# Two attention stages of a decoder kernel: float32 scores from 32-row quadrants in place of three-part bf16 splits

## The chip, the core and the metric

The kernel runs on one core of a Trainium2 chip. The metric is the device time of one execution in microseconds (us), lower is better.

## What is computed

Two post-norm decoder layers over 8 sequences of 128 tokens with 128 features. The reference, cut to what matters here (both self-attentions have 16 heads with 8 features for each query and key):

```python
# layer 0: differential attention with rotary embedding
qkv = jnp.einsum('bnc,dc->bnd', x, W_qkv).reshape(B, N, 6, H, hd).transpose(2, 0, 3, 1, 4)
q = jnp.concatenate((qkv[0], qkv[1]), axis=-1); k = ...; v = ...
q = q * cos + rotate_half(q) * sin;  k = k * cos + rotate_half(k) * sin
q1, q2 = jnp.split(q, 2, axis=-1);  k1, k2 = jnp.split(k, 2, axis=-1)
probs = softmax(q1 @ k1.T * scale) - lam * softmax(q2 @ k2.T * scale)
x = _layernorm(x + (probs @ v) @ W_proj.T)
x = _layernorm(x + cross_attention_1_head(x, ctx))
x = _layernorm(x + moe_top1_8_experts(x))
# layer 1: causal attention, 16 heads of 8
score = jnp.where(causal, q @ k.T, -jnp.inf)
x = _layernorm(x + (softmax(score / sqrt(8)) @ v) @ Wout + bout)
x = _layernorm(x + cross_attention_16_heads_of_64(x, ctx))
x = _layernorm(x + moe_top4_of_16_experts(x))
```

## The kernel before

Each engine has one hand-written program, and semaphores order them. The stages stand one after the other. The attention of layer 0 is called A (16 heads, each with two score matrices for 8 sequences, so 16 tiles of 128x128). The attention of layer 1 is called D: two of its heads form a pair, so there are 8 pairs with 16 tiles each, and a causal mask. "Head" below means a head of A or a pair of D.

**Splits.** A float32 value is cut into three bf16 parts (high, middle, low). VectorE (DVE) multiplies queries and keys with the rotary tables (`rotary`, L1391), GpSimd (POOL) adds the two products (L452), ScalarE (ACT) rounds to a part (`part_hi`, `part_mid`, L1050, L1055), and DVE takes the rest (`rest_part`, `low_part`, L1401, L1406). SyncE (SP) stores the parts in a tensor in HBM, `stackA` or `stackD` (`keep`, L335): 12 stores of 256 KB for A, 6 for D. When all are kept, it loads for each head a stack of 72 rows (3x3 parts of 8 features) of keys and of queries (`load_stacks`, L340), four DMAs with 576 KB in all, four heads ahead, in a ring of 8 buffers.

**One head.** TensorE (PE) computes scores S in four groups g of four tiles (`scores`, L588: stationary queries, moving keys, 72 rows, bf16), each group in one PSUM bank, two banks in turn. DVE takes each group's row maximum, negated (L1326). POOL splits the maxima into three bf16 parts (`split_maxima`, L464), PE transposes them (`head_maxima`, L615), ACT copies them out, and SP moves them as rows 72 to 74 under the head's queries (`move_maxima`, L349). PE then computes the scores again, transposed and with the maximum subtracted, from 75 rows (`scores_t`, L601, called T below), ACT takes the exponential, PE multiplies with the values (`head_values`, L623; four sequences go to four 32-column parts of the array in turn), ACT copies the result, PE transposes it (`head_token`, L638), and DVE divides by the sum (`finish_a`, `finish_d`). In D each group begins with a bf16 matmul of 512 columns that writes the causal mask (L594, L607).

**Order.** It is written out by hand in `heads` (L647): step n computes T of head n, S of heads n+2 and n+3, the maxima of n+1, and values and token of n-1. Between stages `keep_busy` (L583) issues matmuls whose result is not used: 26 ahead of A (L751), 40 ahead of D (L861).

## Time and profile before

| | us |
|---|---|
| median of 3 runs | 562.6 |
| the three runs | 560.61, 589.82, 562.6 |
| the profiled execution | 549.89 |
| its span, first to last instruction | 548.1 |

The profile is of one execution. Of the 548.1 us, A's heads stand from 38.7 to some 118 us, D's from 224.5 to some 275 us. The mean granted TensorE clock was 0.942 of 2.4 GHz. A float32 matmul shows as two records of the weight load and two of the matmul.

### The profile page before, as it was taken

Reading aid. Unit: us, or ns where it says so; the run is one execution under the profiler, and the core shown is the slowest. Engines: PE = TensorE matmul, PEld = TensorE weight load, DVE = VectorE, ACT = ScalarE, POOL = GpSimd, SP = SyncE. Lnnn points to the kernel's source line nnn. Section 1 sums busy time; section 2 is a strip of 40 time slices with the busy share of each in tenths; the row PEclk is TensorE's granted clock in tenths of the full one; section 3 lists DMA queues with packets and bytes.
Section 4 is the critical chain, followed back from the end, with each engine's and each line's share of the span. In section 5 each row is a group of like instructions: output and inputs, shape, how many; then the busy total and the mean of one; then the engine's idle time right before and its main releaser. Section 6 shows DMA issues by size and latency. Waiting matters only on the chain.

```text
span 548.1 us, 11138 instructions
## 1 busy us (share of the span) xinstructions
PE 479.6 (88%) x4127; PEld 347.5 (63%) x4128; DVE 287.5 (52%) x690; ACT 235.7 (43%) x418; POOL 122.7 (22%) x233
## 2 busy tenths in 40 slices
PE   8567999987689988599967999999998999999994
PEld 3425777765538964367644777777785677777773
DVE  2945577717764255455265866666612343333336
ACT  1632567761313403045623666666631624444440
POOL 4722344523100123022141522222201000000001
PEclk9975699999869999799998999999999999999997
DMA  8566355140400003741010000010000101111111
GB/s 225 175 207 160 100 153 153 53 156 0 155 0 2 1 1 115 178 129 48 27 39 12 13 14 13 12 51 1 0 3 0 31 19 40 38 38 38 38 29 38
DMA packets 23130, 34.37 MB, mean 63 GB/s; under 512 B 7681, under 2 KB 15825, under 8 KB 22833
## 3 DMA queue, kind: packets, MB, share of 16 engines
q1 hardware_dynamic: 23088, 33.81, 21.0%
q8 instruction: 28, 0.46, 0.3%
q14 instruction: 14, 0.11, 0.1%
HBM read 28.26 MB, written 5.24 MB: 61 GB/s over the span
## 4 chain that ended last, share of the span: by engine, by line
PE 68%; DVE 15%; DMA 8%; ACT 4%; issue 2%; POOL 1%; SPq 1%; POOLq 0%; DVEq 0%; ACTq 0%
PE ps L1000 10%; PE ps L983 10%; PE ps L899 5%; PE ps L632 4%; PE ps L610 4%; PE ps L597 4%; PE ps L872 3%; PE ps L971 3%; PE ps L880 2%; PE ps L888 2%; DMA stq<-mT 2%; PE ps L807 2%; DMA arena<-mT 2%; PE ps L644 2%; PE ps L841 2%
## 5 line engine op out<-in xcount | busy, mean ns | idle before, releaser
L1326 DVE TENSOR_REDUCE negm<-ps 128x4 f32<-128x512 f32 x96 | 63.7, 687 | 52.1 <-PE ps L597 50.7
L1653 DVE SCALAR_TENSOR_TENSOR racc<-ps,sm,racc 128x128 f32<-128x128 f32 x128 | 36.0, 344 | 63.1 <-PE ps L1000 63.0
L1048 ACT ACTIVATE arena<-ps,w1a 128x512 f32<-128x512 f32 x64 | 43.4, 687 | 59.0 <-PE ps L983 57.8
L1048 ACT ACTIVATE probs<-ps 128x512 f32<-128x512 f32 (+1 forms) x100 | 56.4, 592 | 21.5 <-PE ps L610 20.6
L1000 PEld LDWEIGHTS ps<-w1a,arena 128*128 128x128 f32 x512 | 59.4, 192 | 7.2 <-issue 6.2
L1000 PE MATMUL ps<-w1a,arena 128*128 128x128 f32 x512 | 59.8, 275 | 0.8 <-DVE racc L1644 0.8
L983 PE MATMUL ps<-xT,w1a 128*128 128x512 f32 x128 | 57.9, 594 | 1.4 <-ACT xT L1048 1.4
L1048 ACT ACTIVATE arena<-ps 128x512 f32<-128x512 f32 (+4 forms) x62 | 35.1, 574 | 42.9 <-PE ps L807 15.5
L565 POOL TENSOR_TENSOR probs<-probs,rzE 128x480 f32<-128x480 f32 x32 | 30.6, 986 | 76.0 <-DVE rzE L1591 76.0
L586 PE MATMUL ps<-onesb 128*128 128x512 bf16 x134 | 36.0, 425 | 9.2 <-ACT vall L1048 6.2
L517 POOL TENSOR_SCALAR rstd<-mv 128x4 f32<-128x4 f32 x12 | 2.7, 227 | 182.8 <-DVE mv L1372 182.8
L983 PEld LDWEIGHTS ps<-xT,w1a 128*128 128x128 f32 x128 | 23.0, 190 | 24.4 <-issue 22.2
L899 PEld LDWEIGHTS ps<-arena 128*128 128x128 f32 x256 | 30.4, 192 | 7.8 <-ACT arena L1048 4.2
L899 PE MATMUL ps<-arena 128*128 128x120 f32 x256 | 33.2, 278 | 1.6 <-ACT arena L1048 0.8
L632 PE MATMUL ps<-probs,vs 128*32 128x128 f32 x768 | 31.4, 290 | 0.7 <-issue 0.7
L1578 DVE TENSOR_REDUCE negm<-ps 128x4 f32<-128x480 f32 x32 | 20.9, 654 | 20.8 <-PE ps L899 20.7
L586 PEld LDWEIGHTS ps<-onesb 128*128 128x128 bf16 x134 | 14.0, 107 | 25.8 <-ACT vall L1048 6.4
L1048 ACT ACTIVATE xT<-ps 128x512 f32<-128x512 f32 x10 | 6.0, 597 | 47.3 <-PE ps L713 47.3
L1048 ACT ACTIVATE probs<-probs 128x480 f32<-128x480 f32 x34 | 19.7, 600 | 12.2 <-DVE probs L1580 7.9
L1048 ACT ACTIVATE outT<-ps 128x512 f32<-128x512 f32 x24 | 14.3, 597 | 20.5 <-PE ps L632 20.5
L632 PEld LDWEIGHTS ps<-probs,vs 128*32 128x32 f32 x768 | 19.3, 113 | 5.0 <-issue 1.5
L1048 ACT ACTIVATE mT<-ps 48x128 bf16<-48x128 f32 x24 | 6.5, 270 | 35.6 <-PE ps L620 35.2
(198 smaller groups left out, 857.3 us busy)
## 6 DMA issues: line engine op xcount, KB each, us to landing
stackA<-arena SPq DMA_DIRECT2D x12, 256.0 KB, 2.8
arena<-stackA SPq DMA_DIRECT2D x24, 96.0 KB
arena<-stackA SPq DMA_DIRECT2D x8, 288.0 KB
w1a<-in_w1a SPq DMA_DIRECT2D x1, 2048.0 KB, 7.6
w2a<-in_w2a SPq DMA_DIRECT2D x1, 2048.0 KB, 7.7
w1a<-in_w1b SPq DMA_DIRECT2D x16, 128.0 KB, 2.0
w1a<-in_w2b SPq DMA_DIRECT2D x16, 128.0 KB, 2.1
stackD<-arena SPq DMA_DIRECT2D x6, 256.0 KB
```

The lines of the kernel that those rows point to most:

```text
L565: nc.gpsimd.tensor_tensor(weights, weights, along(rzE[:, slot, 4 * g:4 * g + 4], L), ALU.mult).then_inc(e_norm, 1)
L586: mm(bank(at), onesb[:], fill, start=True, stop=True)
L597: last = mm(o[:, k * P:(k + 1) * P], queries_of[slot][0:ROWS, c, b * P:(b + 1) * P], keys_of[slot][0:ROWS, c, b * P:(b + 1) * P], start=no ...
L610: last = mm(o[:, k * P:(k + 1) * P], keys_of[slot][0:MROW + PARTS, c, b * P:(b + 1) * P], queries_of[slot][0:MROW + PARTS, c, b * P:(b + 1 ...
L632: last = mm(bank(BANK_O + slot % 2)[32 * (b % 4):32 * (b % 4) + 32, col:col + P], vs[:, slot % 2, c if pair else 0, b, :], probs[:, slot % ...
L899: last = mm(bank(BANK_S + g % 2)[:, k * L:(k + 1) * L], qz[:, slot, b, j, :], kE[:, slot, b * L:(b + 1) * L], start=True, stop=True)
L983: mm(bank(BANK_S + u), w1s[:, slot, f * P:(f + 1) * P], xT[:, half * HALF:(half + 1) * HALF], start=True, stop=True).then_inc(g_up, 1)
L1000: last = mm(bank(banks + half)[:, k * P:(k + 1) * P], hid1[:, slot, f, b * P:(b + 1) * P], w2s[:, slot, f, :], start=f == 0, stop=f == F1 - 1)
L1048: return nc.scalar.activation(o, i, f, **kw)
L1326: nc.vector.tensor_reduce(negm[:, slot % 2, 4 * g:4 * g + 4], tiles(bank(BANK_S + g % 2), 4, P), AX.X, ALU.max, negate=True).then_inc(a.ma ...
L1578: nc.vector.tensor_reduce(negm[:, slot, 4 * g:4 * g + 4], s, AX.X, ALU.max).then_inc(e_max, 1)
L1653: last = stt(racc[:, b, :], bank(banks + half)[:, k * P:(k + 1) * P], sm[:, 11, bass.ds(b * E1 + e, 1)], racc[:, b, :], ALU.mult, ALU.add)
```

## The change

Queries, keys and maxima stay float32, in both attentions.

- No splits. For A, POOL still adds the products of the queries (two additions), DVE adds those of the keys itself (`sum_keys`). SP stores four float32 tensors of 512 KB for A and two for D, and once, ahead of them, a row of ones for every head and a tail (256 KB and 184 KB).
- A head's 16 tiles lie in four quadrants: rows 32g to 32g+7 of the buffers hold the 8 features for the 4 tiles of group g, row 32g+8 the ones (keys) or the maxima (queries). A head is loaded by two DMAs of 128 rows x 512 float32, 512 KB in all; most of the 32 rows of a quadrant belong to other heads and aren't used.
- `both_scores` computes two groups of S and two groups of T together, one tile of each in turn, so that four consecutive matmuls stand on the four quadrants (8 or 9 rows deep). In D it writes its four masks first.
- S and T each have a ring of three PSUM banks; values and maxima/token have one bank each.
- POOL's `split_maxima` goes. PE transposes the float32 maxima directly.
- The order in a step: S and T, token of n-2, first half of the values of n-1, S and T, second half of the values, maxima of n+2.
- `keep_busy` ahead of A falls from 26 to 6, ahead of D from 40 to 18. POOL's memsets of ones go.

```diff
-ROWS = PARTS * PARTS * HD
-MROW = ROWS
+QUAD = 32
+MROW = HD
-LOADS = PARTS + 1
+LOADS = 2
+RING_S, RING_T, BANK_V, BANK_M = (0, 1, 2), (3, 4, 5), 6, 7
...
+            def load_stacks(a, h, slot):
+                for t, tile in enumerate((queries_of[slot], keys_of[slot])):
+                    sp.dma_start(tile, bass.AP(stacks, (t * NH + h) * HEAD, [[HALF, 4], [ROW, QUAD], [1, HALF]])
+                                 ).then_inc(a.stack[h % FLIGHT], 16)
...
+            for t, done in enumerate((A.full, A.keys)):
+                for c in range(2):
+                    sp.wait_ge(done, c + 1)
+                    sp.dma_start(bass.AP(stacks, t * NH * HEAD + c * T, [[HEAD, NH], [ROW, HD], [1, T]]),
+                                 rope[:, 2 * (2 * t + c), :]).then_inc(A.kept, 16)
+            sp.wait_ge(A.kept, 16 * 6)
+            heads(A, NH)
...
+            def both_scores(a, scored, turned, causal):
+                cells = []
+                if scored is not None:
+                    n, g0 = scored
+                    if 4 * n + g0 >= 2:
+                        pe.wait_ge(a.max, 4 * n + g0 - 1)
+                    for g in (g0, g0 + 1):
+                        cells.append((bank(RING_S[(4 * n + g) % 3]), queries_of[n % RING], keys_of[n % RING], g, HD, causS, a.s))
+                if turned is not None:
+                    n, g0 = turned
+                    if 4 * n + g0 >= 2:
+                        pe.wait_ge(a.exp, 4 * n + g0 - 1)
+                    for g in (g0, g0 + 1):
+                        cells.insert(2 * (g - g0), (bank(RING_T[(4 * n + g) % 3]), keys_of[n % RING], queries_of[n % RING], g,
+                                                    HD + 1, causT, a.st))
+                if causal:
+                    for o, _, _, _, _, mask, _ in cells:
+                        mm(tiles(o, 4, P), identb[:], over(mask[:], 4), start=True, stop=False)
                 for k in range(4):
+                    cols = slice(k * P, (k + 1) * P)
+                    for o, left, right, g, depth, _, done in cells:
+                        rows = slice(QUAD * g, QUAD * g + depth)
+                        last = mm(o[:, cols], left[rows, cols], right[rows, cols], start=not causal, stop=not causal or k == 3)
+                        if k == 3:
+                            last.then_inc(done, 1)
...
+                nc.tensor.transpose(maxima_bank, negm[:, n % 2, :], ident).then_inc(a.mt, 1)
...
-            keep_busy(26, BANK_M0)
+            keep_busy(6, BANK_M0)
...
-            keep_busy(40, BANK_M0)
+            keep_busy(18, BANK_M0)
...
+            def sum_keys(n):
+                dch.wait()
+                dve.wait_ge(A.mul, n + 1)
+                tt(rope[:, 2 * n, :], rope[:, 2 * n, :], rope[:, 2 * n + 1, :], ALU.subtract if n == 2 else ALU.add
+                   ).then_inc(A.keys, 1)
...
             rotate(2)
-            rest_part(A, 0)
+            sum_keys(2)
             rotate(3)
...
+            sum_keys(3)
```

On PE, one step in the middle of A. Before, one head's cycle reads (L610 is T, L597 is S, L620 the maxima, L632 the values, L644 the token; `w1a`, `arena` and the like are buffers of the ring):

```order
L610 MATMUL ps<-w1a 128x128 x8
L597 MATMUL ps<-arena 128x128 x4
L620 MATMUL ps<-identb,mparts 48x128
L632 MATMUL ps<-probs,vs 32x128 x8
L597 MATMUL ps<-arena 128x128 x4
L632 MATMUL ps<-probs,vs 32x128 x8
L610 MATMUL ps<-w1a 128x128 x8
L597 MATMUL ps<-arena 128x128 x8
L644 MATMUL ps<-con,outT 128x128 x4
```

And the same place of the change (L563 is a tile of S or T, L598 the token, L585 the values, L574 the maxima):

```order
L563 MATMUL ps<-w1a 128x128 x16
L598 MATMUL ps<-con,outT 128x128 x4
L585 MATMUL ps<-probs,vs 32x128 x8
L563 MATMUL ps<-w1a 128x128 x16
L585 MATMUL ps<-probs,vs 32x128 x8
L574 MATMUL ps<-con,negm 16x128
```

Five runs of scores became two with 16 tiles each, half S and half T; the token moved from the end of the cycle between the first scores and the values, and is now of the head before.

On PE in D, one step of the change (L558 is a mask, full depth in bf16):

```order
L558 MATMUL ps<-causT,identb 128x512
L558 MATMUL ps<-causS,identb 128x512
L558 MATMUL ps<-causT,identb 128x512
L558 MATMUL ps<-causS,identb 128x512
L563 MATMUL ps<-w1a 128x128 x16
L598 MATMUL ps<-con,outT 128x128 x4
L585 MATMUL ps<-probs,vs 32x128 x8
L558 MATMUL ps<-causT,identb 128x512
L558 MATMUL ps<-causS,identb 128x512
L558 MATMUL ps<-causT,identb 128x512
L558 MATMUL ps<-causS,identb 128x512
```

The eight masks of a head, each ahead of its own group before, now stand as two blocks of four ahead of the scores.

On SP's queue ahead of A, before (after the loads of the inputs; L338 stores parts, L344 and L346 load a head, L352 moves maxima):

```order
L338 DMA stackA<-arena 128x1024 x3
L344 DMA stk<-stackA 24x2048 x3
L346 DMA stq<-stackA 72x1x2048
L344 DMA stk<-stackA 24x2048 x3
L346 DMA stq<-stackA 72x1x2048
```

And with the change, from the ones on (L349, L350 ones and tail, L354 the four stores, L327 loads of four heads, L333 the maxima):

```order
L349 DMA stacks<-probs 32x4x512
L350 DMA stacks<-probs 92x512
L354 DMA stacks<-arena 16x8x1024 x4
L327 DMA near<-stacks 128x1x512 x8
L333 DMA near<-mT 4x4x128
```

Twelve stores became six, and the four loads of a head two.

## Rows read from the trace of the kernel before

**Rows 1.** The page, part 1 (busy us, share, instructions) and part 2 (granted clock).

```profile
PE 479.6 (88%) x4127; PEld 347.5 (63%) x4128; DVE 287.5 (52%) x690; ACT 235.7 (43%) x418; POOL 122.7 (22%) x233
...
PEclk9975699999869999799998999999999999999997
```

**Rows 2.** Windows of stages: start:end, length, busy us (records) by engine, PEclk, DMA share, GB/s.

```profile
0.00:38.70 38.70, 26.28 (x87) 12.79 (x88) 21.35 (x21) 14.76 (x22) 20.17 (x17) 0.91 0.67 203
38.70:64.00 25.30, 20.45 (x198) 15.49 (x199) 13.84 (x22) 7.42 (x16) 5.54 (x23) 0.53 0.54 141
53.90:64.00 10.10, 10.10 (x113) 7.55 (x113) 4.73 (x8) 4.12 (x9) 2.45 (x9) 0.50 0.35 108
64.00:118.00 54.00, 51.32 (x905) 39.28 (x902) 36.91 (x72) 39.48 (x81) 25.41 (x87) 1.00 0.37 110
233.40:275.00 41.60, 40.02 (x568) 28.00 (x569) 18.95 (x39) 23.42 (x47) 7.40 (x33) 1.00 0.24 65
```

**Rows 3.** Timeline ahead of A: start, length, engine, line, instruction, [idle before <-releaser].

```profile
10.05 6.88 DVE L1395 TENSOR_TENSOR arena<-ps,con 128x1024 f32<-128x1024 f32 x6 [9.17 <-PE ps L728]
...
16.02 15.08 SPq L338 DMA_DIRECT2D stackA<-arena  x12
...
32.96 1.12 SPq L344 DMA_DIRECT2D stk<-stackA  x3
...
38.72 0.61 PE L597 MATMUL ps<-stk,stq 72*128 72x128 bf16 x8 [0.98 <-DMA stq<-stackA]
...
43.23 0.30 PE L620 MATMUL ps<-identb,mparts 128*48 128x128 bf16 x1 [0.47 <-POOL mparts L476]
...
48.06 1.03 PE L610 MATMUL ps<-stq,stk 75*128 75x128 bf16 x8 [0.83 <-DMA stq<-mT]
```

**Rows 4.** Timeline of PE, one head of A.

```profile
85.63 0.68 PE L610 MATMUL ps<-stq,stk 75*128 75x128 bf16 x8
...
86.46 0.24 PE L620 MATMUL ps<-identb,mparts 128*48 128x128 bf16 x1
...
86.63 0.64 PE L632 MATMUL ps<-probs,vs 128*32 128x128 f32 x16
...
87.21 0.40 PE L597 MATMUL ps<-w1a 72*128 72x128 bf16 x4
...
87.53 0.64 PE L632 MATMUL ps<-probs,vs 128*32 128x128 f32 x16
...
89.55 0.72 PE L610 MATMUL ps<-stq,stk 75*128 75x128 bf16 x8
```

**Rows 5.** Chain of waits, pieces in order of time: start, length, what (records).

```profile
268.92 0.22 PE ps L607
269.14 0.23 PE ps L610 x4
269.37 1.01 PE ps L632 x32
...
398.93 1.92 PE ps L922 x32
...
448.82 3.57 PE ps L1000 x32
```

**Rows 6.** Timeline of DVE, the same head of A.

```profile
85.03 1.29 DVE L1326 TENSOR_REDUCE negm<-ps 128x4 f32<-128x512 f32 x2 [0.66 <-PE ps L597]
...
86.52 0.42 DVE L1354 TENSOR_TENSOR ot<-ps,rz 128x256 f32<-128x256 f32 x1
```

**Rows 7.** Timeline ahead of D, DVE, SP and PE.

```profile
206.75 1.28 DVE L1543 TENSOR_SCALAR arena<-ps,bqkD 128x1024 f32<-128x1024 f32 x1 [0.36 <-PE ps L853]
...
218.92 1.14 SPq L344 DMA_DIRECT2D stk<-stackD  x3
...
233.36 0.39 PE L607 MATMUL ps<-causT,identb 128*128 128x512 bf16 x1 [0.36 <-DMA stq<-mT]
```

**Rows 8.** Timeline of PE, the same place in two neighbouring heads of D.

```profile
244.88 0.65 PE L632 MATMUL ps<-probs,vs 128*32 128x128 f32 x16
...
250.39 0.64 PE L632 MATMUL ps<-probs,vs 128*32 128x128 f32 x16
```

More of the change, by code:

```diff
@@ L382, in _ @@
             load(w2a[:], d["w2a"], ld_f)
-            for p in range(PARTS):
-                for t in range(2):
-                    keep(D, t, p, bass.AP(
-                        stackD, p * HD * ROW, [[HEAD, PAIRS], [T, 2 * HD], [1, T]]) if t == 0 else bass.AP(
-                        stackD, PAIRS * HEAD + p * ROW, [[PARTS * ROW, PAIRS * HD], [T, 2], [1, T]]))
-            heads(D, PAIRS, stackD)
+            for t in range(2):
+                sp.wait_ge(D.full, t + 1)
+                sp.dma_start(bass.AP(stacks, t * NH * HEAD, [[HEAD, PAIRS], [T, 2 * HD], [1, T]]),
+                             rope[:, 2 * t, :]).then_inc(D.kept, 16)
+            sp.wait_ge(D.kept, 16 * 2)
+            heads(D, PAIRS)
             def weights(pair, slot):
@@ L551, in _ @@
             rsqrt(3, 1)
-            pool.wait_ge(D.lo, 2)
-            pool.wait_ge(D.kept, 16 * 6)
+            pool.wait_ge(D.kept, 16 * 2)
             pool.wait_ge(ln_rstd, 8)
@@ L675, in heads, with loaded @@
-                for h in range(2):
-                    pe.wait_ge(a.stack[h], (a.turns + 1) * 16 * LOADS)
-                    for g in range(4):
-                        scores(a, h, h, g, causal)
-                        if h == 1 and g == 1:
-                            head_maxima(a, 0, 0)
-                pe.wait_ge(a.stack[2], (a.turns + 1) * 16 * LOADS)
-                scores(a, 2, 2, 0, causal)
-                scores(a, 2, 2, 1, causal)
-                for n in range(count + 1):
-                    step(n, n % RING)
+                def loaded(n):
+                    pe.wait_ge(a.stack[n % FLIGHT], (a.turns + n // FLIGHT + 1) * 16 * LOADS)
@@ L687, in finish @@
+                for n in range(-3, count + 2):
+                    step(n)
             def finish(a, chunks, w):
@@ L1048, in fn, with exponentials @@
                 return nc.scalar.activation(o, i, f, **kw)
-            def part_hi(a, n, src):
-                act.wait_ge(a.full, n + 1)
-                fn(part[:, n, 0, :], src, ACT.Copy).then_inc(a.hi, 1)
-            def part_mid(a, n, src):
-                act.wait_ge(a.rest, n + 1)
-                fn(part[:, n, 1, :], src, ACT.Copy).then_inc(a.mid, 1)
             def heads(a, count):
-                def exponentials(n, slot, g):
+                def exponentials(n, g):
                     act.wait_ge(a.st, 4 * n + g + 1)
-                    if g == 0 and not early(n, 2):
+                    if g == 0 and n >= 2:
@@ L1093, in heads, with step @@
-                copy_maxima(0, 0)
-                for n in range(count + 1):
-                    step(n, n % RING)
+                    fn(outT[:], bank(BANK_V), ACT.Copy).then_inc(a.ot, 1)
+                def step(n):
+                    if 0 <= n < count:
+                        for g in range(3):
+                            exponentials(n, g)
+                    if 0 <= n - 1 < count:
+                        copy_outputs(n - 1)
+                    if n + 2 < count:
+                        copy_maxima(n + 2)
+                    if 0 <= n < count:
+                        exponentials(n, 3)
@@ L1097, in finish @@
+                for n in range(-2, count + 1):
+                    step(n)
             def finish(a, chunks):
```

310 lines of the change are left out of this document (92 added, 218 removed).

## The prediction

> **What bounds the kernel now.** I read the page first [rows 1]: TensorE (PE) is busy for 88% of the span, every other engine for about half or less. So a microsecond is won where PE waits or works less, and nowhere else. Then I cut the span into stages with the windows [rows 2]. Ahead of A (0 to 38.7 us) PE is busy for 26.3 us, and much of that is matmuls without use. In the middle of A (64 to 118) it is busy for 51.3 of 54.0 us at clock 1.00, in D's heads for 40.0 of 41.6. Between them lie the first heads of A: 38.7 to 64 has a mean clock of 0.53, and from 53.9 to 64 PE is busy without a gap at 0.50, the lower of its two levels (1.2 of 2.4 GHz). Other stages aren't touched by the change. Third came the timelines ahead of A and of D [rows 3, 7]: there DVE, POOL and ACT make bf16 parts, the DMAs store them, and PE waits. Last, one head of A and one of D on PE [rows 4, 8], to price what is added.
>
> **Ahead of A: what goes.** Before, DVE starts the rotary products at 10.05; six of its eight take 6.88 us, so one takes 1.15. The last store of a part is issued at 31.1 (16.02 + 15.08), the first load of a head at 32.96, the first scores stand at 38.72, and the first T, from which on whole heads are made, at 48.06 [rows 3]. After: DVE makes six products (16.9), adds the third tensor (some 1.2, as the products take, 18.1), makes two more (20.4) and adds (21.6). POOL's two sums for the queries lie beside that. SP issues the last store at 21.7 in place of 31.1. The six stores carry 2.44 MB from about 15.7 on; at the 203 GB/s that the stage has on average [rows 2] they would end at 27.7, at 300 at 24. Before, it took 1.9 us from the last store's issue to the first load [rows 3]; the stores are now twice as large each, so I take 3.5: first load at 25.2. From the first load to the first scores it was 5.8 us; there are now two DMAs in place of four and 128 rows in place of 24 and 72, so I take 4.4: first scores at 29.6, against 38.7. From there to T it was 9.3 us, of which 4.8 lie between the maxima (43.23) and T, because the loads of four heads stand ahead of the maxima in the queues. Later the same move takes less. I take 7.6, because the first scores now run on two quadrants alone, which is slower (below), and the move behind emptier queues is faster: T at 37.2. That is 11 us less. If the queues don't empty sooner, it is 6; if all is at its fastest, 13.
>
> **Ahead of D: what goes.** The second tensor is ready at 208.0 (206.75 + 1.28), the first load is issued at 218.92, and T starts at 233.36 [rows 7]. The two 512 KB stores can be issued at 206.5 and 208.1; with 3.5 us for the last, loads start at 211.6, 7.3 earlier. The rest is 14.4 us before. The masks are the same, and the same gains and losses as in A apply: I take 13.9. So 8 us, bounds 5 and 10. `keep_busy` falls from 40 to 18, and these lie beside the waiting: no term of their own, but the clock may be lower when the heads start, as it already was in A before [rows 2].
>
> **The heads: what is added.** S and T of a head were 32 bf16 matmuls. Four of them take 0.22 to 0.23 us [rows 5], so 32 take 1.8. Now they are 32 float32 matmuls, 64 records. This trace has no matmul on a quarter of the rows. It has float32 matmuls in three forms [rows 5]: full (L1000), 32 records in 3.57, 0.112 each; on two halves of the columns (L922), 32 in 1.92, 0.060; on four quarters of the columns (L632), 32 in 1.01. Sixteen of the last take 0.58 (86.63 to 87.21) [rows 4], so sixteen more take 0.43, which is 0.027 each, and the change of form behind them 0.15. The rate follows the number of parts. Rows in quarters may do as columns in quarters do (64 x 0.027 = 1.7 us, no cost) or not overlap at all (64 x 0.112 = 7.2, 5.4 more in each of 24 heads, 130 in all). I take the near end, because four independent parts overlap fully in L632, and keep both.
>
> The quarter of columns has a quarter of the weight columns to load too, so L632 does not say which of the two was shared. The Trainium skill ("TensorE: Matmul & The Clock Gate", section "LDWEIGHTS") says that a weight load takes the time of its columns however few rows it has. A score tile has all 128, so by that rule the gain of L632 need not carry over, unless loads of several quadrants run together, which the skill ("TensorEngine Tiling (Array Packing)", "Key Properties") says that they do. No row here shows which; the sum by the first alone would be the slow rival's.
>
> Changes of form: S to values costs 0.32 where its four matmuls take 0.22 (87.21 to 87.53) [rows 4], so 0.10 in, 0.15 out. Before a head of A had two such pairs, 0.5 us. By the order above it now has three (scores, token, values, scores, values, maxima): 0.25 more. The same page of tiling says that a change of mode drains the engine; the trace agrees with these 0.10 and 0.15. A head of A took 3.92 (85.63 to 89.55) [rows 4]. It contains some waiting (part of it for the maxima's DMA) that the two steps of lead now cover, so I take 4.0. DVE is not late: four maxima at 0.65 and 0.7 for the division make 3.3 [rows 6]. But two groups of S now end together, and the next block waits for one maximum after both, which keeps the period from falling under 3.9. Thirteen heads cost 1 us. The last three have only T, on two quadrants: by L922's 0.060 its 32 records take 1.9 against 0.9, of which waits in that tail hide half: 1.5. A: 2.5 in all.
>
> A pair of D takes 5.51 (244.88 to 250.39), with eight masks at 0.22 [rows 5, 8]. PE is all that counts there. The masks now stand ahead of quadrant scores, so four pairs of changes in place of two: 0.5 more, less 0.1 on the scores: 5.9. Five pairs: 2; the last three, 0.8 each: 2.4. D: 4.5.
>
> **Sum.** -11 + 2.5 - 8 + 4.5 = -12, to be set against 549.9, the profiled execution's own time (span 548.1 and 1.8 around it): 538. The median of the runs is 562.6, 12.7 above that execution, so runs differ by as much as the change is worth. The same difference from the median gives 550.6, and I forecast 550. In all of this, A's first three heads run at half clock as before. What POOL is spared (maxima in three parts) and the ones cost nothing: they lie ahead of nothing late.
>
> **Rivals.** *Weight loads in turn (slower).* Place: both blocks of scores in each step. If each record of a quadrant needs what a full one needs, 24 x 5.4 = 130: 680. If only two quadrants overlap (0.060), 64 x 0.060 = 3.8, 2.1 more per head, 50 in all: 600. It decides from about 0.035 us per record, where 24 heads x 64 x 0.008 = 12 eats the gain. For it: nothing here has 128 columns of float32 weights at less than 0.11. Against: L632.
>
> *The lower clock stays (slower).* Place: A's heads, perhaps D's. PE was busy for 10 us on end and still had 0.50 [rows 2]. If quadrant matmuls 8 rows deep don't bring the clock up, a head of A takes some 2.9 more (its 3.2 us of matmuls double, less waits), for 13 heads 38: 588; D's pairs another 8 x 4.7 = 38: 626. It pays back the gain from the fifth such head on. Against: values, token and masks are still there.
>
> *Nothing won ahead of the heads.* The DMAs were at 0.67 of their time ahead of A [rows 2]. If 2.4 MB of stores and 2 MB of loads bound the start, A wins 5 and D 4 and the heads give back 7: about 561.
>
> **How the numbers follow.** Forecast 0.55 (own range 538 to 558), loads in turn 0.14 at 680 and 0.08 at 600, lower clock 0.13, nothing won 0.10. Less than 2% (11.3 us) either way counts as no change, about what a measurement of this kernel can tell. Faster takes 0.40 of the forecast's 0.55 and 0.03 of the last case: 0.43. No change: 0.15, 0.05 and 0.02 of a clock that comes up late: 0.22. Slower: 0.35. The range leaves out 680 and little else: 535 to 627.
>
> **What would show it.** The first T of A near 37 and of D near 225; score records at about 0.03 us at clock 1.00; a head of A in 3.9 to 4.1 and a pair of D in 5.8 to 6.0. It is wrong if score records stand above 0.035, if PEclk in A's middle is 0.5, or if the first loads still start after 28.

## The result, and the profile after

The changed kernel takes 632.25 us in the median of 10 runs (630.83 to 641.96), the kernel before 562.89 on the same chip (10 runs, 557.47 to 591.67). The ratio is 1.128, with a 95% interval of 1.124 to 1.133: slower by 12.8%, where 550 was forecast, and 5 us above the upper end of the range. Every time given for a kernel is the median of all its runs, while a ratio and its interval compare only the fast runs of the two kernels, so that it is not the quotient of the two medians. The kernel before varies by some 30 us from run to run, and its time goes with its mean granted clock: 0.940 in its fastest run beside e15_rows_warm (552.0 us), 0.867 in its slowest (584.7). The changed one varies by 11 us, at a mean clock of 0.807 to 0.828 in every run.

The page of the changed kernel (profiled execution 629.69 us, span 627.9), parts 1 and 2, beside [rows 1]:

```profile
PE 549.8 (88%) x4853; PEld 399.4 (64%) x4854; DVE 272.5 (43%) x679; ACT 223.6 (36%) x406; POOL 84.1 (13%) x131
...
PEclk9955555555688699955599979999999998999998
...
DMA  8522222200303000122110100000100000111110
```

DVE, ACT and POOL are spared 66 us between them, as meant. PE has 70 us more. A slice is 15.7 us: from 31 us to 157, nearly the whole of A, the granted clock is at half (1.2 of 2.4 GHz); before, it stood at 1.00 from 64 us on [rows 2]. The windows of the stages (columns as in rows 2):

```profile
0.00:34.00 34.00, 19.79 (x67) 10.41 (x68) 12.22 (x14) 7.19 (x14) 7.55 (x15) 0.93 0.64 206
34.00:49.76 15.76, 11.01 (x82) 9.17 (x82) 6.44 (x10) 0.53 (x2) 0.00 (x0) 0.50 0.27 102
49.76:167.00 117.24, 115.16 (x1498) 87.36 (x1498) 43.21 (x82) 45.62 (x93) 16.06 (x42) 0.50 0.17 60
...
277.40:350.00 72.60, 66.56 (x832) 40.94 (x832) 23.53 (x44) 22.32 (x47) 1.77 (x6) 0.76 0.16 57
```

The third row is the result in one line: PE works 115 of 117 us, and the clock is 0.50 throughout.

A's start and end, in the timelines of SP and PE (start, length, engine, line, instruction, what ended the idle time ahead of it), beside [rows 3]:

```profile
16.64 4.71 SPq L354 DMA_DIRECT2D stacks<-arena  x4
26.22 12.01 SPq L327 DMA_DIRECT2D near<-stacks  x8
...
34.02 2.08 PE L563 MATMUL ps<-near 8*128 8x128 f32 x16 [9.58 <-DMA near<-stacks]
36.92 2.08 PE L563 MATMUL ps<-near 8*128 8x128 f32 x16 [0.82 <-DVE negm L1241]
...
49.76 0.60 PE L563 MATMUL ps<-near 9*128 9x128 f32 x4 [1.73 <-DMA near<-mT]
...
170.26 1.24 PE L538 MATMUL ps<-onesb 128*128 128x512 bf16 x5
```

The last store is issued at 21.4 (16.64 + 4.71), 9.7 us earlier than before, and the first load at 26.2, 6.7 earlier. Yet the first T comes at 49.8, 1.7 us later than before. What was won ahead of the loads is lost in them. The same ahead of D, beside [rows 7]:

```profile
256.55 3.69 PE L795 MATMUL ps<-xT,wqkD 128*128 128x512 f32 x8
...
277.45 1.01 PE L558 MATMUL ps<-causS,identb 128*128 128x512 bf16 x2 [11.55 <-DMA near<-stacks]
...
296.76 0.58 PE L558 MATMUL ps<-causT,identb 128*128 128x512 bf16 x1 [0.56 <-DVE negm L1241]
...
353.02 1.24 PE L538 MATMUL ps<-onesb 128*128 128x512 bf16 x5
```

The same ends and starts in the kernel before (the first T of A stands at 48.06 in rows 3, the first T of D at 233.36 in rows 7):

```profile
118.53 1.24 PE L586 MATMUL ps<-onesb 128*128 128x512 bf16 x5
...
203.01 3.69 PE L853 MATMUL ps<-xT,wqkD 128*128 128x512 f32 x8
...
274.43 1.24 PE L586 MATMUL ps<-onesb 128*128 128x512 bf16 x5
```

The ledger of the 79.8 us between the two spans: start of A +1.7; A from the first T to its end 70.5 to 120.5, +50.0; the stages between 84.5 to 86.3, +1.8; start of D (from the projection on PE to the first T) 30.4 to 40.2, +9.9; D from the first T to its end 41.1 to 56.3, +15.2; the rest +1.2.

Now a block of scores (two groups of S and two of T, 16 tiles, 32 records) at each clock. In A at half clock (block ahead of the values) and in D at full clock (between masks and token):

```profile
104.23 0.42 PE L563 MATMUL ps<-w1a 9*128 9x128 f32 x1
104.24 0.42 PE L563 MATMUL ps<-near 8*128 8x128 f32 x1
104.24 0.42 PE L563 MATMUL ps<-w1a 9*128 9x128 f32 x1
104.25 0.42 PE L563 MATMUL ps<-near 8*128 8x128 f32 x1
104.44 0.42 PE L563 MATMUL ps<-w1a 9*128 9x128 f32 x1
```

```profile
315.76 0.37 PE L563 MATMUL ps<-near 9*128 9x128 f32 x1
...
316.31 0.27 PE L563 MATMUL ps<-near 9*128 9x128 f32 x1
...
316.42 0.27 PE L563 MATMUL ps<-near 9*128 9x128 f32 x1
...
316.87 0.66 PE L598 MATMUL ps<-con,outT 128*128 128x128 f32 x4
```

Four records, one for each quadrant, start within 0.02 us of each other, and the next four 0.21 us later at half clock, 0.11 at full clock: 0.0275 us a record at full clock. The block of 32 takes 1.11 us (315.76 to 316.87) with the changes of form on both sides of it. A head of A takes 7.43 us (token at 101.16, the next at 108.58), where it took 3.92 [rows 4].

So two things must be explained: a clock that doesn't come up, and loads that take back the start.

### The profile page after: what moved, and what is told of

Its sections match the earlier page's. It is cut to its first block, busy times and chain, and to the rows that moved or that the text cites. A ratio compares the mean times of both kernels' runs of the same rounds, so it can differ in the third digit from the quotient of the medians.

```text
span 627.9 us, 12334 instructions
## 1 busy us (share of the span) xinstructions
PE 549.8 (88%) x4853; PEld 399.4 (64%) x4854; DVE 272.5 (43%) x679; ACT 223.6 (36%) x406; POOL 84.1 (13%) x131
## 4 chain that ended last, share of the span: by engine, by line
PE 76%; DVE 12%; DMA 6%; ACT 3%; issue 2%; POOL 1%; SPq 0%; POOLq 0%; DVEq 0%; ACTq 0%
PE ps L563 16%; PE ps L942 9%; PE ps L925 9%; PE ps L585 7%; PE ps L841 4%; PE ps L558 4%; PE ps L598 3%; PE ps L814 2%; PE ps L913 2%; DMA near<-stacks 2%; PE ps L822 2%; DMA stacks<-arena 2%; PE ps L830 2%; PE ps L749 2%; PE ps L783 2%
## 5 line engine op out<-in xcount | busy, mean ns | idle before, releaser
L1241 DVE TENSOR_REDUCE negm<-ps 128x4 f32<-128x512 f32 x96 | 61.8, 686 | 126.9 <-PE ps L563 126.9
L563 PE MATMUL ps<-near 8*128 8x128 f32 (+1 forms) x768 | 76.7, 420 | 15.7 <-DMA near<-stacks 9.6
L563 PEld LDWEIGHTS ps<-near 8*128 8x128 f32 (+1 forms) x768 | 65.9, 309 | 31.2 <-issue 25.4
L563 PE MATMUL ps<-w1a 8*128 8x128 f32 (+1 forms) x768 | 69.4, 385 | 0.0
L942 PEld LDWEIGHTS ps<-w1a,arena 128*128 128x128 f32 x512 | 61.0, 196 | 7.2 <-issue 6.2
L563 PEld LDWEIGHTS ps<-w1a 8*128 8x128 f32 (+1 forms) x768 | 59.2, 277 | 8.4 <-issue 8.4
L585 PE MATMUL ps<-probs,vs 128*32 128x128 f32 x768 | 44.9, 377 | 0.0
L841 PEld LDWEIGHTS ps<-arena 128*128 128x128 f32 x256 | 30.4, 192 | 7.4 <-ACT arena L990 3.8
L585 PEld LDWEIGHTS ps<-probs,vs 128*32 128x32 f32 x768 | 25.6, 144 | 11.9 <-issue 10.0
L990 ACT ACTIVATE mT<-ps 16x128 f32<-16x128 f32 x24 | 6.1, 253 | 62.6 <-PE ps L574 62.6
L538 PE MATMUL ps<-onesb 128*128 128x512 bf16 x92 | 25.5, 428 | 3.0 <-DVE sm L1413 2.1
```

Of the source, the lines that this page charges most:

```text
L538: mm(bank(at), onesb[:], fill, start=True, stop=True)
L563: last = mm(o[:, cols], left[rows, cols], right[rows, cols], start=not causal, stop=not causal or k == 3)
L585: last = mm(bank(BANK_V)[32 * (b % 4):32 * (b % 4) + 32, col:col + P], vs[:, n % 2, c if pair else 0, b, :], probs[:, n % 2, c * B + b, :] ...
L841: last = mm(bank(BANK_S + g % 2)[:, k * L:(k + 1) * L], qz[:, slot, b, j, :], kE[:, slot, b * L:(b + 1) * L], start=True, stop=True)
L942: last = mm(bank(banks + half)[:, k * P:(k + 1) * P], hid1[:, slot, f, b * P:(b + 1) * P], w2s[:, slot, f, :], start=f == 0, stop=f == F1 - 1)
L990: return nc.scalar.activation(o, i, f, **kw)
```

## The experiments

All times are medians; "before" is the kernel before, run beside each experiment on the same chip. I began with three theories of A's clock: *entry* (the clock falls while PE waits for the first loads, and stays where it fell), *content* (score matmuls on 8 or 9 of the 32 rows of each quadrant don't hold the clock up), and *cut* (too few fillers).

**e1_warm: fillers up to the first scores.**

```diff
-            keep_busy(6, BANK_M0)
+            keep_busy(60, BANK_M0)
...
-            keep_busy(18, BANK_M0)
+            keep_busy(74, BANK_M0)
```

> The change with keep_busy ahead of A raised from 6 to 60 and ahead of D from 18 to 74, so that PE has no gap before the first scores. Theory 'entry': the clock stays low in A only because the heads start cold after a gap of 9.6 us; once they start at 2.4 GHz they keep it. Then A's middle stands at PEclk 1.00, a head of A takes about 4.3 to 5.2 us instead of 7.43, and the run takes about 570 us. Rival 'content': quadrant matmuls of 8 or 9 rows keep the clock at 1.2 GHz, whatever stood ahead; then the clock falls again within the first heads of A and the run stays within 10 us of 632.

632.5 us, ratio 1.143 (1.131 to 1.154). The windows of A:

```profile
24.00:39.00 15.00, 14.15 (x78) 6.82 (x78) 1.25 (x4) 0.64 (x2) 0.00 (x0) 1.00 0.32 125
39.00:42.00 3.00, 2.14 (x24) 1.88 (x24) 1.63 (x3) 0.00 (x0) 0.00 (x0) 0.58 0.26 100
...
60.00:160.00 100.00, 100.00 (x1321) 75.49 (x1318) 38.67 (x75) 38.99 (x81) 15.15 (x40) 0.50 0.16 56
```

PE enters A at full clock and loses it within some microseconds of scores, and then works 100 of 100 us at 0.50. Entry falls as the cause, and with 60 and 74 fillers in place, too few fillers do not explain it either.

**e4_cut: the kernel before with the changed kernel's fillers.**

```diff
-            keep_busy(26, BANK_M0)
+            keep_busy(6, BANK_M0)
...
-            keep_busy(40, BANK_M0)
+            keep_busy(18, BANK_M0)
```

> The kernel before with only the keep_busy ahead of A cut from 26 to 6 and ahead of D from 40 to 18. Theory 'content': the bf16 scores lift the clock by themselves, and the run stays within 10 us of 563. Rival 'cut': the missing filler is what holds the clock down in the change; then A's middle falls to 0.50, its heads to 6.8 us, and the run takes about 600 us.

571.5 us, its runs from 551.7 to 576.9, against 564.9 (552.7 to 571.1) for the kernel before. The fastest runs of the two are 1 us apart (551.7 and 552.7), so no effect of the fillers shows above the spread. The profile is of an execution of 570.2 us, and it is not the clean case that the theory asked for:

```profile
60.00:86.00 26.00, 26.00 (x271) 20.74 (x263) 12.68 (x23) 11.25 (x23) 7.27 (x27) 0.50 0.30 95
86.00:125.00 39.00, 38.76 (x539) 29.86 (x537) 24.17 (x45) 22.91 (x48) 15.71 (x56) 0.76 0.27 80
```

Its clock stood at 0.50 up to 105 us, through most of A's middle, where the profiled execution of the kernel before has 1.00 from 64 us on [rows 2]. So scores on 72 rows don't make sure of the clock: it came up, but 40 us later. What it doesn't do is stay at half for all of A. That cut is not the cause in the changed kernel is shown by e1_warm above, and by e6_zero below, which has the same 6 and 18 fillers and full clock.

**e3_deep: the same number of score matmuls, each on 32 rows of its quadrant.** The added rows are those of other heads, so it computes other sums.

```diff
-                        rows = slice(QUAD * g, QUAD * g + depth)
+                        rows = slice(QUAD * g, QUAD * g + QUAD)
```

> The change with all score matmuls over 32 rows of each quadrant instead of 8 or 9 (the sums then take in rows of other heads, so the scores are other numbers; the instructions and their order are the same). Theory 'rows': the clock follows how much of the array works, so 128 working rows bring A to PEclk 1.00, a head to 4.3 to 5.2 us and the run to about 565 to 585 us. Rival 'form': what counts is the kind of instruction, not its depth: A stays at 0.50 and the run within 5 us of 632.

591.4 us, 41 less than the changed kernel, ratio 1.067 (1.058 to 1.075). The windows of A:

```profile
50.00:60.00 10.00, 7.76 (x117) 6.37 (x121) 3.83 (x7) 3.39 (x7) 0.00 (x0) 0.50 0.27 101
60.00:136.00 76.00, 63.23 (x1421) 48.71 (x1422) 40.16 (x79) 42.81 (x87) 16.53 (x44) 0.99 0.24 88
```

The clock comes up at 60 us and stays. Records, bytes and order are the same; only the rows at work differ. Content holds. A's heads take 5.36 us here (tokens at 100.82 and 106.18), though, not the 4.0 of the prediction: e8_rows_deep below shows why. But do rows count, or what is in them?

**e6_zero: 32 rows, with zeros in rows 9 to 31 of the keys.** The sums are the reference's. The keys' buffers are zeroed once, and the keys loaded as four DMAs of 9 rows:

```diff
+                        for q in range(4):
+                            sp.dma_start(tile[QUAD * q:QUAD * q + HD + 1], bass.AP(
+                                stacks, (t * NH + h) * HEAD + q * HALF, [[ROW, HD + 1], [1, HALF]])).then_inc(a.stack[h % FLIGHT], 16)
...
-                        rows = slice(QUAD * g, QUAD * g + depth)
+                        rows = slice(QUAD * g, QUAD * g + QUAD)
```

> The changed kernel with score matmuls that read all 32 rows of each quadrant, where rows 9 to 31 of the keys' buffers are zeros (set once), so that the sums are the same; the keys are loaded as four DMAs of 9 rows. Theory A (rows that take part bring the clock up, whatever their values): clock 1.00 in A from 60 us on, as with 32 rows of data (591.4 us), and with a quarter of the keys' bytes 575 to 592. Theory B (the values count, and zeros draw nothing): clock 0.50 through A, 628 to 635. Rival C (the SP queue with 5 issues a head binds): clock up but heads of A above 5.5 us, 592 to 605.

574.4 us, ratio 1.035 (1.027 to 1.043) to before's 560.4. A's windows, and one of its heads:

```profile
48.00:60.00 12.00, 10.43 (x178) 8.58 (x182) 5.73 (x10) 4.68 (x11) 0.30 (x1) 0.58 0.18 59
60.00:122.00 62.00, 59.79 (x1363) 46.04 (x1356) 38.79 (x77) 41.38 (x85) 16.15 (x43) 1.00 0.22 66
```

```profile
107.84 0.66 PE L608 MATMUL ps<-con,outT 128*128 128x128 f32 x4
...
112.02 0.66 PE L608 MATMUL ps<-con,outT 128*128 128x128 f32 x4
```

Rows that multiply by zero hold the clock as well as data does. A head takes 4.18 us in place of 7.43, and the whole is 58 us cheaper (the keys' loads changed as well; the next run has them too, and leaves 55 us to the rows). The rows cost no time of their own: records still start 0.0275 us apart.

**e12_16rows: e6_zero with 16 rows.**

```diff
-                        rows = slice(QUAD * g, QUAD * g + QUAD)
+                        rows = slice(QUAD * g, QUAD * g + 16)
```

> e6_zero (574.4 us) with 16 rows of each quadrant in every score matmul in place of 32. Theory (the share of rows at work decides, and 16 of 32 with the full-depth transposes and value matmuls are near the change): clock between 0.6 and 1.0 in A, 574 to 610. Rival (16 rows are as little as 8): clock 0.50 in all of A, 625 to 635.

629.9 us; the clock is 0.50 in all of A:

```profile
60.00:165.00 105.00, 104.32 (x1349) 78.38 (x1341) 39.11 (x76) 41.43 (x86) 15.99 (x42) 0.50 0.11 34
```

The rival holds: 16 rows do no more than 8. This run differs from e6_zero in the rows alone, so their difference, 55.5 us (53 by the two ratios, since they ran on two chips), is the price of the clock. Where between 16 and 32 rows it turns wasn't tried.

**e11_T32: e6_zero with 32 rows in T, 8 in S.**

```diff
-                        rows = slice(QUAD * g, QUAD * g + QUAD)
+                        rows = slice(QUAD * g, QUAD * g + (QUAD if depth > HD else depth))
```

> e6_zero (574.4 us) with 32 rows only in the score matmuls that the exponentials read, and 8 in those that the maxima read: half of A's score matmuls at each depth. Theory (the clock goes by the share of the array's rows at work in all): either it still comes up, later or for part of A, 575 to 600, or it stays at 0.50, above 625; a value between 600 and 625 would be a clock that goes up and down in A. Rival (any 32-row matmuls suffice): clock 1.00 from 65 us, 574 to 577.

Three executions took 627.4 to 630.2 us and one 586.8. The profiled one (630.2) had 0.50 through A. With half of the score matmuls at full depth the clock can go either way: the mean granted clock was 0.820 to 0.826 in the three and 0.891 in the one. So the median (628.1) means little. The forecast of "one or the other" was right; a value between didn't come.

**e7_fill2: the changed kernel with two bf16 matmuls, 128 rows deep, ahead of each block of scores in A.**

```diff
+                for _ in range(0 if causal else 2):
+                    mm(tiles(cells[0][0], 4, P), identb[:], over(causS[:], 4), start=True, stop=True)
```

> The changed kernel with two more matmuls ahead of every block of score matmuls of A (four a head), bf16, 128 rows deep and 512 columns, whose result the scores overwrite: 0.21 us each at full clock, 0.43 at half, so a head of A has 1.7 us more of them at half clock and 0.9 at full. Theory (what keeps the clock down in A is that only 8 or 9 rows of each quadrant work; full-depth work lifts it): clock 1.00 in A by 65 us, a head 4.2 + 0.9 = 5.1 or, where the loads bind, 5.3 us, in place of 7.43: 592 to 602. Rival (a fifth of the time at full depth is not enough): clock 0.50, heads 9.1 us, 655 to 662. Rival between: clock 0.6 to 0.8 in A, 605 to 640.

619.4 us, ratio 1.113 (1.100 to 1.125): the case between. The windows of A:

```profile
60.00:80.00 20.00, 19.38 (x263) 12.21 (x260) 7.10 (x13) 7.13 (x16) 1.44 (x4) 0.59 0.18 63
80.00:110.00 30.00, 29.65 (x596) 19.47 (x595) 18.17 (x35) 16.06 (x33) 6.61 (x17) 1.00 0.27 96
110.00:150.00 40.00, 38.74 (x595) 24.95 (x596) 16.01 (x32) 18.55 (x39) 7.18 (x19) 0.83 0.11 40
```

Full-depth work that is added lifts the clock for a part of A, and costs its own time.

**e2_spread: each load as four DMAs of 32 rows**, to see why the first scores come 7.8 us after the first load.

```diff
-                    sp.dma_start(tile, bass.AP(stacks, (t * NH + h) * HEAD, [[HALF, 4], [ROW, QUAD], [1, HALF]])
+                    for q in range(4):
+                        sp.dma_start(tile[QUAD * q:QUAD * q + QUAD], bass.AP(
+                            stacks, (t * NH + h) * HEAD + q * HALF, [[ROW, QUAD], [1, HALF]])).then_inc(a.stack[h % FLIGHT], 16)
```

> The change with each 256 KB load of a head issued as four DMAs of 32 rows instead of one of 4x32 rows. Theory: the one DMA runs on 4 of 16 DMA engines (DMA share 0.26, 100 GB/s in the loads); spread, the first scores of A stand near 30 us in place of 34.0, T of head 0 near 40 in place of 49.8, and D's start wins about 8 us: about 615 us in all, with the clock still low in A. Rival: the rate is HBM's or the queue's; then DMA share stays near 0.26 and nothing moves. Second rival: SP's eight issues a head (0.37 us each) take as long as the transfer, and less than 5 us are won.

631.0 us, ratio 1.137 (1.123 to 1.150). First scores at 32.6, 5.3 us after the first load, the share of the DMAs 0.41 in place of 0.27; SP takes 3.95 us to issue the eight DMAs of a head. The first T comes at 47.1, 2.6 us earlier than in the changed kernel, but its median is only 1.3 us lower. The rival with SP's issue holds: less than 5 us are won.

**e5_rows: each load from 128 rows that follow one another.** The bytes are other rows (and the exponentials' scale 0.01 keeps them finite), so it computes other numbers.

```diff
-                    sp.dma_start(tile, bass.AP(stacks, (t * NH + h) * HEAD, [[HALF, 4], [ROW, QUAD], [1, HALF]])
+                    sp.dma_start(tile, bass.AP(stacks, (t * NH + h) * HEAD, [[HALF, P], [1, HALF]])
```

> The changed kernel (632 us) with each load of a head (128 partitions x 512) taken from 128 rows of the DRAM tensor that lie one behind the other, in place of four overlapping groups of 32 rows. Same bytes, same number of DMAs, another form of the source alone; the scores are then those of other rows and the exponentials' scale is 0.01 so that they stay finite, so it computes other numbers of the same shapes. Theory (the form of the source, led by a dimension of 4, leaves the load with a quarter of the DMA engines: share 0.26, 2.6 us a load): the share rises above 0.6 during the loads, the first scores start near 29 in place of 34.0 and the first T near 44 in place of 49.8, D the same 5 us earlier; with the clock of A at 0.50 as before the time is 620 to 625. Rival (the bytes or the reading of DRAM bound it): nothing moves, 630 to 634. Rival (what comes earlier is taken by SP's issue at 0.5 us a load): first scores 31 to 32, 627 to 630.

625.0 us, ratio 1.125 (1.114 to 1.136). During the loads (26 to 34 us) the DMAs' share is 0.78 at 258 GB/s, where the changed kernel has 0.27 at 101 from 28 to 42:

```profile
26.00:34.00 8.00, 2.95 (x24) 2.69 (x26) 1.29 (x2) 0.00 (x0) 0.00 (x0) 0.69 0.78 258
```

And on its timeline of PE:

```profile
30.23 2.08 PE L563 MATMUL ps<-near 8*128 8x128 f32 x16 [5.94 <-DMA near<-stacks]
```

First scores at 30.2, 3.8 us earlier; the first T at 44.8. The theory holds. The load was led by a dimension of 4, and about a quarter of the engines' time was in use. The Trainium skill says just this ("DMA: Bandwidth & Descriptors", section "Why a DMA increments its semaphore by 16 and not by 1"): a DMA from such a queue is split over the largest number up to 16 that divides the sizes of both sides' slowest dimensions, here 4. The share of 0.27 agrees with 4 of 16; which engines worked isn't in the rows read.

**e8_rows_deep: e5_rows with 32 rows in every score matmul.**

> As e5_rows, and all score matmuls read 32 rows of each quadrant in place of 8 or 9 (they compute other sums). Theory (the clock goes by how many rows of the array work, and the loads bind A's heads once the clock is up): clock 1.00 in A from before 60 us, heads of A 4.0 to 4.2 us instead of the 5.3 us that they took with 32 rows and the slow loads, so A is 18 to 25 us shorter than in that kernel (591.4) and the time 560 to 572, about that of the kernel before (562.9). Rival (the moving of maxima, not the loads, held the heads at 5.3 us): heads stay at 5.0 or more, 580 to 590. Rival (the clock in A comes up by chance of other things): clock stays 0.50, 620 or more.

569.8 us, ratio 1.027 (1.019 to 1.035), 21.6 below e3_deep: with the clock up, the slow loads had held A's heads at 5.4 us. They now take 4.3 (token at 101.75, the next at 106.05).

**e9_wide: e6_zero with the queries of four heads side by side in DRAM,** so that their load is 128 rows that follow one another.

```diff
+                        sp.dma_start(bass.AP(wide, (2 * c + j) * QUAD * HALF, [[P * HALF, 4], [HALF, QUAD], [1, HALF]]),
+                                     rope[:, 2 * c, j * HALF:(j + 1) * HALF]).then_inc(A.kept, 16)
...
+                        sp.dma_start(tile, bass.AP(wide, (h // 4 * P + h % 4 * HD) * HALF, [[HALF, P], [1, HALF]])
```

> The kernel with 32-row score matmuls on zeroed key rows (574.4 us; before on its chip 560.4), and the queries of four heads interleaved in DRAM (32 rows a quadrant without a gap) so that a load of queries is 128 consecutive rows; row 8 of the queries is then another head's row while the maxima are formed, which shifts all scores of a query alike and cancels. Four stores of queries in place of two in A, and in place of one in D. Theory (the loads led by a dimension of 4 cost the start of A and of D, 5.2 us a load): first scores of A at 30.5 to 31.5 in place of 33.6, of D 3 us earlier after the stores than in e6_zero, time 567 to 570. Rival (the five issues a head on SP, and the added stores, take what the loads give): 573 to 576.

577.1 us, ratio 1.035 (1.023 to 1.047); no gain, for a reason that I had not named. I had made the new stores of A led by 4. The window shows it, and in the timeline the first scores of A wait to 39.8:

```profile
31.00:36.00 5.00, 0.00 (x0) 0.00 (x0) 0.00 (x0) 0.00 (x0) 0.00 (x0) 0.50 0.26 103
```

```profile
39.83 2.08 PE L584 MATMUL ps<-near 32*128 32x128 f32 x16 [14.71 <-DMA near<-stacks]
```

It is the same form of a transfer in the other direction, at the same rate: a second sight of the mechanism.

**e10_wide_warm: e9_wide with 24 and 40 fillers ahead of A and D, and three ahead of each block of scores in the first steps.**

```diff
+                    if -2 <= n < 1:
+                        keep_busy(3, BANK_V)
```

> e9_wide with full-depth filler matmuls where PE waits: 24 in place of 6 ahead of A's heads, 40 in place of 18 ahead of D's, and three ahead of every block of scores in the first three steps of each attention, where PE stood 0.87 us after each block for the maxima of DVE. Theory (the clock comes up 20 us late in A and in D because PE is idle and then works in short blocks there): clock 1.00 in the first steps, a block of S 1.1 in place of 2.1 us, so each start 4 to 6 us shorter and the time 555 to 562, below the kernel before on the same chip (about 560 to 563). Rival (DVE's maxima bind the first steps, and the clock falls there all the same): within 2 us of e9_wide. Rival (the fillers delay the first scores): slower than e9_wide by 1 to 4 us.

569.0 us, 8.1 less than e9_wide, ratio 1.020 (1.006 to 1.035), above the 555 to 562 of the theory. All of the gain is D's, where the clock was 1.00 from the start. In A, PE still idled for 9.8 us behind the slow stores, and the clock was 0.50 up to 58 us.

**e13_zero_warm: e6_zero with 30 and 56 fillers, and the same three in the first steps.**

```diff
-            keep_busy(6, BANK_M0)
+            keep_busy(30, BANK_M0)
...
-            keep_busy(18, BANK_M0)
+            keep_busy(56, BANK_M0)
```

> e6_zero (574.4 us; before 560.4 on its chip) with full-depth filler matmuls where PE waits: 30 in place of 6 ahead of A's heads, 56 in place of 18 ahead of D's, and three ahead of every block of scores in the first three steps of each attention. Theory (the clock falls while PE waits for the first loads, and stays at half through the first steps): with PE busy up to the first scores (33.6 us in A, 226.6 in D) the clock stays 1.00, D shortens by 8.5 us as it did from e9_wide to e10_wide_warm (71.0 to 62.5 us) and A by 5 to 8; time 558 to 562, level with the kernel before. Rival (in A the clock falls all the same, since the first steps have too little full-depth work, as it fell at 39 us where only the fillers ahead were added): D alone gains, 564 to 568. Rival (fillers delay): above 568.

564.8 us against 565.1, ratio 1.014 (1.005 to 1.024). Its profiled execution (557.0 us) has clock 1.00 from the first scores of A (33.88) to A's end (115.0). The theory, 558 to 562, held in that execution and in one more (559.4); the other four of the six took 564.2 to 567.2, which is the range of the rival, at a mean clock of 0.954 to 0.959 where the two have 0.973 and 0.968. So the fillers keep the clock up in some executions, not in all.

**e14_rows_only: e13_zero_warm with the queries, too, loaded as four DMAs of the 8 rows that are used; 24 and 46 fillers.**

```diff
+                    for q in range(4):
+                        sp.dma_start(tile[QUAD * q:QUAD * q + HD + t], bass.AP(
+                            stacks, (t * NH + h) * HEAD + q * HALF, [[ROW, HD + t], [1, HALF]])).then_inc(a.stack[h % FLIGHT], 16)
```

> As e13_zero_warm, but queries too are loaded as four DMAs of the 8 rows that are used (the rows behind them are zeroed once), so no load is led by a dimension of 4; eight issues a head on SP in place of five; 24 and 46 fillers ahead in place of 30 and 56. Theory (the landing of the first loads, 5.9 us after the first issue in e6_zero against 3.5 with loads of 128 consecutive rows, sets the first scores): first scores of A at 31 to 32.5 and of D 2 to 4 us earlier than in e13_zero_warm; time 3 to 5 us below e13_zero_warm, 554 to 559. Rival (SP at 8 x 0.32 = 2.6 us a head, and the fourth head's loads issued 10 us after the first's, take it back): within 1.5 us of e13_zero_warm, or above it.

559.3 us against 565.1, ratio 1.005 (0.999 to 1.011). First scores at 31.55, but PE idled 2.94 us ahead of them, and the clock was 0.51 from 33 to 36 us and 0.50 from 36 to 48.

**e15_rows_warm: e14_rows_only with 40 and 54 fillers, which closes that gap.**

```diff
-            keep_busy(24, BANK_M0)
+            keep_busy(40, BANK_M0)
...
-            keep_busy(46, BANK_M0)
+            keep_busy(54, BANK_M0)
```

> e14_rows_only (559.3 us) with 40 in place of 24 fillers ahead of A's heads and 54 in place of 46 ahead of D's, so that PE works up to the first scores. Theory (the idle 2.94 us ahead of A's first scores let the clock fall, which cost A 5 us as the difference in the end of A between the two kernels shows, 119.8 against 115.0): clock 1.00 in all of A, first T at 41 to 42, A's end at 112 to 113, time 550 to 555, 1 to 2% below the kernel before. Rival (the clock falls in A's first steps anyway, since the maxima let PE wait): no change, 558 to 561. In no theory does the first T come to 37 us: six blocks of scores at 1.95 us each, bound by DVE's two maxima, stand between 31.5 and 43.

556.5 us against 561.4, ratio 1.002 (0.998 to 1.006): level with the kernel before, some 75 us below the changed one, and 1.5 above the upper end expected; the 1 to 2% below the kernel before didn't come. Its 12 runs lie within 5.6 us of each other, those of the kernel before within 33. Its granted clock on the page, and its timeline of PE:

```profile
PEclk9999999999689999999995999999999999999998
```

```profile
32.36 1.16 PE L569 MATMUL ps<-near 32*128 32x128 f32 x16
34.37 1.16 PE L569 MATMUL ps<-near 32*128 32x128 f32 x16
...
42.14 1.17 PE L569 MATMUL ps<-near 32*128 32x128 f32 x32
...
113.31 1.24 PE L544 MATMUL ps<-onesb 128*128 128x512 bf16 x5
...
198.27 3.69 PE L805 MATMUL ps<-xT,wqkD 128*128 128x512 f32 x8
...
228.16 0.39 PE L564 MATMUL ps<-causT,identb 128*128 128x512 bf16 x1
...
278.28 1.24 PE L544 MATMUL ps<-onesb 128*128 128x512 bf16 x5
```

Against the kernel before: first T of A 5.9 us earlier; A from there to its end 71.2 for 70.5; D's start 29.9 for 30.4; D from the first T to its end 50.1 for 41.1. So D's heads, 9 us dearer even at full clock, eat what A's start gives. A's heads are dearer at full clock too (4.3 us for 3.9); the kernel before lost as much to its half clock up to 64 us.

## Why the prediction was wrong

**The step that failed** is the one that let A's heads come up to full clock. The working priced a head at 4.0 us "at clock 1.00" from the few heads on that the kernel before takes, and wrote that "A's first three heads run at half clock as before". The windows show half clock up to 167 us, so for all 16. That is the rival "The lower clock stays", which was given 0.13 and priced A at 38 us; it was 50 by the ledger. e3_deep, e6_zero and e12_16rows show the cause: the same instructions in the same order run at 1.00 with 32 rows of each quadrant and at 0.50 with 16, 9 or 8. What in the chip makes the clock follow the rows, no run shows. What spoke against the rival, "values, token and masks are still there", was a guess about how much of such work is enough, and no row bore on it. The row that should have raised the chance was in hand: PE busy without a gap at 0.50 for 10 us [rows 2], where the scores filled 72 rows. The rival's price was low because it took waits out of a head's 3.2 us of matmuls; the head went to 7.43, with nothing hidden, and the last heads paid too.

The price of 4.0 hid a second miss, which the clock covered: at full clock, with the loads as they were, a head took 5.4 us (e3_deep). The working had no term for the loads in the middle of A. Only with the loads mended as well did it come to 4.2 to 4.3 (e6_zero, e8_rows_deep).

**The start of A, -11 forecast, +1.7 measured.** The issues came nearly as worked out (last store 21.4 for 21.7; first load 26.2 for 25.2, since the stores took 4.9 us from there and not 3.5). The terms that failed are the "4.4" from the first load to the first scores (7.8 measured) and the "7.6" from there to T (15.7). The first took two DMAs in place of four for a gain, and never looked at their form: 256 KB at 100 GB/s is 2.6 us, 5.2 a head, which e5_rows turned into first scores 3.8 us earlier. The second is the clock again: five blocks of S alone stand there, each 2.08 us at half clock with 0.8 of waiting for DVE behind it. With fast loads and full clock (e15_rows_warm) the first load to the first scores is the 4.4 us of the working (27.95 to 32.36), first scores to T is 9.8 us (9.3 before), and the blocks come every 2.0 us. So in the best run here A's start gives 5.9 of the 11.

**The start of D, -8 forecast, +9.9 measured,** for the same two reasons; 8 loads take SP 12.5 us, and PE waits 11.55 us for the first. With both mended it is -0.5. There, the stores are the rest: issued by 203.9, while the first load starts at 211.65, 7.7 us later where 3.5 were taken. The kernel before already took 5.1 there (last store issued at 213.85, first load at 218.92), and the 3.5 was worked out from A's 1.9 alone. The store of D is led by a dimension of 8, and while it alone runs the DMAs' share is 0.47 at 158 GB/s (205 to 210 us). No run changed that, so that it is the cause is only argued.

**The heads of D, +4.5 forecast, +15.2 measured.** At full clock it is +9.0 (e15_rows_warm); the other 6.2 are clock, by the difference of the two. A pair takes 6.21 us (mask at 314.81, the same mask at 321.02) where 5.9 was taken; which of its changes of form cost more isn't taken apart. The last three pairs are the larger miss. From the mask below to D's end it is 19.6 us, in the kernel before 14.6: 5.0 more, where 2.4 was taken.

```profile
333.45 0.38 PE L558 MATMUL ps<-causT,identb 128*128 128x512 bf16 x1
```

```profile
259.83 0.38 PE L607 MATMUL ps<-causT,identb 128*128 128x512 bf16 x1
```

There only T is left, on two quadrants, and its 16 records take 1.09 us, as long as 32 records on four: 0.068 each at full clock, where the working took 0.060 and let waits hide half.

**What was right.** "Rows in quarters may do as columns in quarters do" was the widest bound of the working, 130 us, and the near end came: 0.0275 a record for 0.027. Both forms of the rival "Weight loads in turn" fall with that row. That sparing POOL brings nothing within the heads fits the ledger; no run tries it alone.

**"Nothing won ahead of the heads"** came true as far as the place goes, but not for its reason: the DMAs' bytes didn't bound the start, the form of the transfers did, and the clock behind them. The DMAs' share during the loads was 0.27.

**A slip in the signs.** The prediction looks for the first T of D near 225, which is 233.36 less D's own 8 us and leaves out that A would end 8.5 us earlier; by its own sum it is near 217. The forecast of the time doesn't rest on it.

## What to carry to other kernels

A matmul that fills fewer rows of the array may be as fast in itself and still cost double, through the clock of everything around it; when the rows of a tiled matmul go down, check the granted clock where PE is busy without a gap, and try zero rows up to the full depth, which added no time to a record here and gave 55 us (e6_zero against e12_16rows). Look at the first dimension of every transfer on the path, loads and stores: with 4 there, a load ran at 101 GB/s in place of 258. And fillers ahead of a stage help only where the stage itself can hold the clock: they gave nothing with 8 rows (e1_warm), and 8 us with 32 (e10_wide_warm, with a few more fillers in the first steps).

## What the runs showed of the hardware

- Four float32 matmuls of 128 columns on four row quadrants run fully side by side, weight loads too: four records start every 0.11 us at full clock, 0.21 at half. On two quadrants, 16 records take the 1.1 us that 32 take on four. The Trainium skill ("TensorEngine Tiling (Array Packing)", "Key Properties") has it so; the sentence on a weight load's time ("TensorE: Matmul & The Clock Gate", "LDWEIGHTS") doesn't contradict it, since the loads lie beside each other.
- A busy PE is no promise of a full clock: 100 of 100 us busy at 0.50 (e1_warm), with full-depth transposes and value matmuls among the work. The Trainium skill tells of a clock that is set by how busy PE has been ("TensorE: Matmul & The Clock Gate", "What's actually happening"); by busy time alone it would have come up, and the measurement decides. Zeros count like data: 1.00 in A from 60 us on with zeros in rows 9 to 31 (e6_zero), 0.99 with other heads' rows there (e3_deep). With scores on 72 rows the clock came up, but at 64 us in one execution (the kernel before) and at 105 in another (e4_cut).
- With half of the scores at 32 rows the outcome was 627 to 630 us in three executions and 586.8 in one (e11_T32): near the change, a kernel has two times.
- SP took 0.49 us to issue a load of 32 rows (3.95 for eight, e2_spread) and 0.39 for one of 9 rows (1.56 for four, e13_zero_warm).
